# A vision tower on one core: bias and patch tail as full-height fp32r stacks, POOL's sums behind two waits, the loop written out

## The edit

The patch tail, fp32 with 48 rows before, becomes two fp32r products of 112 rows: the weights hold the high part in rows 0 to 47 and the low part in rows 64 to 111, and the data stand twice, once as a high part (written by ScalarE, `tail_high`) and once as a low part (written by POOL, `tail_low`). Both are made a group or two ahead; the tail of the first group is loaded first of all. The bias product, fp32 with 9 rows before, becomes one fp32r product of 128 rows, with the biases as high and low parts in a stack; the count matrix is written twice by VectorE and transposed at 128 columns. POOL's sums of expert products wait until z of the current group is normalised (the first two) and until the queries of the next group are (the last two). VectorE's final addition (`output`) moves behind the first row maximum. The groups of all engines but SyncE are written out. The scratch for dynamic DMA is set to 2048.

```diff
-        def groups(engine, body):
-            body(0, 0)
-            body(1, 1)
-            with engine.Fori(2, GROUPS - 3, 2) as g:
-                body(g, 0)
-                body(g + 1, 1)
-            body(GROUPS - 2, 0)
-            body(GROUPS - 1, 1)
+        def groups(body):
+            for g in range(GROUPS):
+                body(g, g % 2)
...
# SyncE
             def load_x(g):
+                if isinstance(g, int) and g == 0:
+                    load_tail(0)
                 for i, (a, b) in enumerate(PIECES):
...
-                need(sp, acc_full, g - 1)
+                if not (isinstance(g, int) and g == 0):
+                    load_tail(g)
+
+            def load_tail(g):
+                need(sp, xtlo_done, g - 1)
                 src = A["x_tail"][bass.ds(g, 1), :, :].rearrange("g p t -> (g p) t")
                 sp.dma_start(x_tail[:, :], src).then_inc(x_in[-1].sem, 16)
# TensorE
-                        need(pe, x_in[-1], g)
-                        mm(acc[:, :], w_patch_tail[:, :], x_tail[:, :], start=False, stop=True)\
+                        need(pe, xtlo_done, g)
+                        mm(acc[:, :], w_tail[:, :], x_tail_hi[:, :], start=False, stop=False)
+                        mm(acc[:, :], w_tail[:, :], x_tail_lo[:, :], start=False, stop=True)\
                             .then_inc(acc_full.sem, 1)
...
-                    last = nc.tensor.transpose(count_bank(g)[0:EXPERTS + 1, ...], count[0:rows, t, :], ident[0:rows, 0:rows])
+                    last = nc.tensor.transpose(count_bank(g)[0:BIAS_ROWS, ...], count[0:rows, t, :], ident[0:rows, 0:rows])
...
-                    mm(dst, out_bias[:, :], count_t[:, 0:n], start=False, stop=True).then_inc(sht_full.sem, 1)
+                    mm(dst, bias_s[:, :], count_t[:, 0:n], start=False, stop=True).then_inc(sht_full.sem, 1)
# ScalarE
+            def tail_high(g):
+                need(act, x_in[-1], g)
+                need(act, acc_full, g - 1)
+                go(x_tail_hi[:, :], x_tail[:, :]).then_inc(xthi_done.sem, 1)
...
+            tail_high(0)
             act.wait_ge(cpe.sem, 1)
             go(hn_cls_t[:, :], B1[:, 0:128]).then_inc(cact.sem, 1)
             natural(0, 0)
             normed_t(0)
+            tail_high(1)
...
                 if lean:
                     counts_out(g - 1, TOK)
+                else:
+                    tail_high(g + 2)
                 exps(g, 3)
# VectorE
-                v.tensor_tensor(cnt, e_row[...], bcast(g_sel[r, 0:T], EG), ALU.mult).then_inc(count_done.sem, 1)
+                for first in (0, EXPERTS + 1):
+                    cnt = count[r, 0:T, first:first + EXPERTS].rearrange("p t (a e) -> p t a e", e=EG)
+                    v.tensor_tensor(cnt, e_row[...], bcast(g_sel[r, 0:T], EG), ALU.mult).then_inc(count_done.sem, 1)
...
-                if last and has_last(g - 1):
-                    output(g - 2, TILES, 128)
                 if last:
                     hidden_mul(g - 1, 2, TOK)
                     hidden_mul(g - 1, 3, TOK)
                 row_maxes(g, 0)
+                if last and has_last(g - 1):
+                    output(g - 2, TILES, 128)
# POOL
+            def tail_low(g):
+                need(pool, xthi_done, g)
+                need(pool, acc_full, g - 1)
+                q.tensor_tensor(x_tail_lo[:, :], x_tail[:, :], x_tail_hi[:, :].bitcast(F32), ALU.subtract)\
+                    .then_inc(xtlo_done.sem, 1)
+
+            tail_low(0)
             q.memset(neg_half[:, :], -0.5).then_inc(pool_init.sem, 1)
...
             norm_scale1(0)
+            tail_low(1)
             pool.wait_ge(cdve.sem, 11)
...
                 class_value(g, 0)
+                if has_patch(g):
+                    tail_low(g + 2)
                 class_value(g, 1)
                 if nxt:
                     norm_scale1(g + 1)
                 norm_scale2(g, TILES, 128)
+                need(pool, z_done, g)
+                if last:
+                    expert_sum(g - 1, 0, 128)
                 if last and nxt:
-                    for t in range(TILES - 1):
-                        expert_sum(g - 1, t, 128)
-                elif last:
-                    expert_sum(g - 1, 0, 128)
+                    expert_sum(g - 1, 1, 128)
                 z_low(g, TOK)
+                if nxt:
+                    need(pool, qn_done, g + 1)
                 if last and nxt:
-                    expert_sum(g - 1, TILES - 1, 128)
+                    expert_sum(g - 1, 2, 128)
+                    expert_sum(g - 1, 3, 128)
```

More of the change, by code:

```diff
@@ L48 @@
 NGATE = 2 + EXPERTS
+BIAS_ROWS = 128
+TAIL_ROWS = 64 + NTAIL
 ATTN_EPS = 1e-6
@@ L55 @@
 C_ID, C_PAR, C_TRI, C_THR, C_HROW, C_HMASK, C_PMASK = 0, 128, 130, 146, 150, 158, 286
-C_HEAD = 302
-NCONST = 310
+C_HEAD, C_BIAS = 302, 310
+NCONST = 312
 V_POS, V_TOK_B, V_BK, V_BV, V_SCALE, V_BIAS = NCONST, NCONST + 64, NCONST + 65, NCONST + 66, NCONST + 67, NCONST + 68
@@ L75, in shape_constants @@
     c[:, C_HEAD:C_HEAD + HEADS] = (p[:, None] // DH) == np.arange(HEADS)
+    c[:, C_BIAS] = np.where(p <= EXPERTS, 1, -1)
+    c[:, C_BIAS + 1] = p > EXPERTS
     return c
@@ L109, in vit_tower @@
         w_patch = sb("w_patch", [128, NMAIN, D])
-        w_patch_tail = sb("w_patch_tail", [NTAIL, D])
+        w_patch_tail = sb("w_patch_tail", [TAIL_ROWS, D])
+        w_tail = sb("w_tail", [TAIL_ROWS, D], F32R)
         bq_row = sb("bq_row", [128, D])
@@ L118, in vit_tower @@
         w_eout_hi = sb("w_eout_hi", [128, HC, EXPERTS, D], F32R)
-        out_bias = sb("out_bias", [EXPERTS + 1, D])
+        out_bias = sb("out_bias", [BIAS_ROWS, D])
+        bias_s = sb("bias_s", [BIAS_ROWS, D], F32R)
+        bias_hi = sb("bias_hi", [BIAS_ROWS, D], F32R)
+        bias_own = sb("bias_own", [BIAS_ROWS, 2, D])
         w_attn = sb("w_attn", [128, 4, D])
@@ L128, in vit_tower @@
         x_main = sb("x_main", [128, NMAIN, TOK])
-        x_tail = sb("x_tail", [NTAIL, TOK])
+        x_tail = sb("x_tail", [TAIL_ROWS, TOK])
+        x_tail_hi = sb("x_tail_hi", [TAIL_ROWS, TOK], F32R)
+        x_tail_lo = sb("x_tail_lo", [TAIL_ROWS, TOK], F32R)
         h_t = [sb(f"h_t{i}", [128, TOK]) for i in range(2)]
@@ L181, in vit_tower @@
         e_top = sb("e_top", [128, TILES * 2, EG])
-        count = sb("count", [128, TILES, EXPERTS + 1])
+        count = sb("count", [128, TILES, BIAS_ROWS])
         e_keep = sb("e_keep", [128, TILES, EXPERTS])
@@ L186, in vit_tower @@
         comb = sb("comb", [128, TILES, EXPERTS])
-        count_t = sb("count_t", [EXPERTS + 1, TOK])
+        count_t = sb("count_t", [BIAS_ROWS, TOK], F32R)
         silu = [sb(f"silu{i}", [128, TOK]) for i in range(2)]
@@ L246, in vit_tower @@
         x_used = ev("x_used", len(PIECES))
+        xthi_done, xtlo_done, wt_done = ev("xthi_done"), ev("xtlo_done"), ev("wt_done", 0)
         stored = ev("stored", 32)
@@ L272, in vit_tower @@
         g_full, shift_done, rexp_done = ev("g_full"), ev("shift_done"), ev("rexp_done")
-        route_step, comb_done, count_done = ev("route_step", 17), ev("comb_done"), ev("count_done")
+        route_step, comb_done, count_done = ev("route_step", 17), ev("comb_done"), ev("count_done", 2)
         cnt_full, cnt_done = ev("cnt_full"), ev("cnt_done")
@@ L576, in counts @@
                 for t in range(tiles):
-                    last = nc.tensor.transpose(count_bank(g)[0:EXPERTS + 1, t * 128:t * 128 + rows], count[0:rows, t, :],
+                    last = nc.tensor.transpose(count_bank(g)[0:BIAS_ROWS, t * 128:t * 128 + rows], count[0:rows, t, :],
                                                ident[0:rows, 0:rows])
@@ L670, in _ @@
             patch(0, 0, NMAIN)
-            pe.wait_ge(w_first.sem, FIRST)
+            pe.wait_ge(wt_done.sem, 2)
             patch(0, NMAIN, NMAIN + 1)
@@ L724, in body @@
                     gates(0, TILES, 128)
-                    pe.wait_ge(wlo_done.sem, 4)
+                    pe.wait_ge(wlo_done.sem, 6)
                 if last:
@@ L804, in body @@
                     expert(g - 1, 7, 128)
-            groups(pe, body)
+            groups(body)
             L = GROUPS - 1
@@ L935, in counts_out @@
                 need(act, cnt_full, g)
-                go(count_t[:, 0:n], count_bank(g)[0:EXPERTS + 1, 0:n]).then_inc(cnt_done.sem, 1)
+                go(count_t[:, 0:n], count_bank(g)[0:BIAS_ROWS, 0:n]).then_inc(cnt_done.sem, 1)
             def shared_out(g, n):
@@ L961, in weights_high @@
                         .then_inc(whi_done.sem, 1)
+                go(bias_hi[:, :], out_bias[:, :]).then_inc(whi_done.sem, 1)
+                go(bias_own[:, 0, :], out_bias[:, :], scale=const[0:BIAS_ROWS, C_BIAS + 1:C_BIAS + 2]).then_inc(whi_done.sem, 1)
             def class_columns():
@@ L1031, in body @@
                     z_out(g, TOK)
-            groups(act, body)
+            groups(body)
             L = GROUPS - 1
@@ L1235, in choose @@
```

(44 more changed lines are left out.)

## The program it belongs to

```python
patches = X.reshape(B, C, 8, 28, 8, 28).transpose(0, 2, 4, 1, 3, 5).reshape(B, 64, 2352)
tokens = einsum('bpi,hi->bph', patches, W) + b            # 2352 -> 128
h = concatenate([class_token, tokens], axis=1) * pos_embed
q, k, v = relu(x @ Wq.T + bq), relu(x @ Wk.T + bk), x @ Wv.T + bv   # x = layernorm(h), 8 heads of 16
attn = softmax(einsum('bhnd,bhmd->bhnm', q, k) / (k.sum(-1, keepdims=True) + 1e-6))
h = h + (einsum('bhnm,bhmd->bhnd', attn, v) merged) @ Wo.T + bo
# feed-forward on flat = layernorm(layernorm(h)) * ln_scale + ln_bias
out_shared = swiglu(flat @ shared_in_w.T) @ shared_out_w.T + shared_out_b
g_idx = argmax(flat @ group_gate_w.T + group_bias)        # 2 groups of 4 experts
topv, topi = top_k(softmax(e_logits of the group + expert_bias), 2), renormalised
routed = cnt @ expert_out_bias                            # cnt: 1 for each of the two experts chosen
for e in range(8):
    routed += comb[:, e:e+1] * (swiglu(flat @ expert_in_w.T) @ expert_out_weight[e].T)
h = h + out_shared + routed
```

## Where the time went without the edit

| | before |
|---|---|
| median of 3 runs | 526.9 us |
| profiled execution, its time | 527.09 us |
| its span | 525.1 us |
| granted TensorE clock, mean of the span | 0.949 |
| TensorE busy | 478.2 us (91%) |
| VectorE busy | 319.8 us (61%) |
| ScalarE busy | 184.6 us (35%) |
| POOL busy | 174.1 us (33%) |
| data moved by DMA | 44.71 MB, mean 85 GB/s |

### Its profile

How to read it: one execution, slowest core, us unless ns; L and a number is a source line. 1 busy time by engine, 2 the same in 40 slices (tenths; PEclk the granted TensorE clock), 3 DMA queues, 4 the chain that set the end, 5 groups by cost and what they waited for, 6 DMA issues and landing times.

```text
span 525.1 us, 7237 instructions
## 1 busy us (share of the span) xinstructions
PE 478.2 (91%) x2322; PEld 322.8 (61%) x2322; DVE 319.8 (61%) x869; ACT 184.6 (35%) x342; POOL 174.1 (33%) x213
## 2 busy tenths in 40 slices
PE   5999996999999999999999999999968797898974
PEld 2355555855775577656765577557756575687562
DVE  0043346365877577675767586758667758764672
ACT  0026214541174225621463127322842273223120
POOL 6012301220371118311641155204721552137054
PEclk9989996799999999999999999999989896989788
DMA  8996570046004520253015400000000010000001
GB/s 336 353 413 216 189 218 30 0 134 223 13 1 141 171 79 2 82 179 127 1 41 180 166 0 20 0 0 0 20 2 0 1 21 1 0 2 2 20 0 22
DMA packets 14413, 44.71 MB, mean 85 GB/s; under 512 B 1721, under 2 KB 7090, under 8 KB 14386
## 3 DMA queue, kind: packets, MB, share of 16 engines
q1 hardware_dynamic: 12882, 42.39, 24.3%
q10 hardware_dynamic: 1504, 1.99, 1.1%
HBM read 42.24 MB, written 2.13 MB: 85 GB/s over the span
## 4 chain that ended last, share of the span: by engine, by line
PE 68%; DVE 15%; issue 7%; POOL 4%; DMA 3%; SPq 3%; ACT 1%; DVEq 0%; POOLq 0%
PE acc L421 22%; PE O L511 5%; PE B L407 4%; PE scores L485 4%; DMA x_main<-in_x_main 3%; DVE z_nat L1085 2%; SPq L385 2%; PE B L464 2%; PE C L588 2%; PE B L450 2%; PE C L562 2%; PE B L445 2%; PE C L563 2%; PE scores L623 1%; PE C L564 1%
## 5 line engine op out<-in xcount | busy, mean ns | idle before, releaser
L421 PE MATMUL acc<-x_main,w_patch 128*128 128x512 f32 x288 | 140.2, 616 | 6.6 <-DMA w_patch<-in_w_patch 6.0
L421 PEld LDWEIGHTS acc<-x_main,w_patch 128*128 128x128 f32 x288 | 51.4, 194 | 51.6 <-issue 41.7
L1572 POOL TENSOR_TENSOR prod<-prod 128x512 f32<-128x512 f32 (+1 forms) x33 | 42.7, 1294 | 18.8 <-DVE prod L1298 18.8
L511 PEld LDWEIGHTS O<-v_bd,probs_t 128*128 128x128 f32 x256 | 32.8, 195 | 23.0 <-ACT probs_t L844 11.6
L844 ACT ACTIVATE probs<-shift 128x512 f32<-128x512 f32 x32 | 20.2, 630 | 74.0 <-DVE shift L1137 74.0
L1565 POOL TENSOR_TENSOR hidden_lo<-silu,hidden_hi 128x512 fp32r<-128x512 f32 (+1 forms) x18 | 20.9, 1163 | 76.0 <-ACT hidden_hi L844 75.9
L511 PE MATMUL O<-v_bd,probs_t 128*128 128x64 f32 (+1 forms) x256 | 34.9, 280 | 4.9 <-ACT probs_t L844 4.9
L1133 DVE TENSOR_REDUCE row_max<-scores 128x8 f32<-128x520 f32 x32 | 22.3, 698 | 22.1 <-PE scores L485 21.9
L844 ACT ACTIVATE probs_t<-B 128x512 f32<-128x512 f32 x32 | 19.0, 594 | 43.8 <-PE B L407 43.2
L1534 POOL TENSOR_TENSOR p_cls<-exp_cls,row_rec 128x16 f32<-128x16 f32 x16 | 3.5, 222 | 91.1 <-DVE row_rec L1153 91.1
L1298 DVE TENSOR_TENSOR prod<-scores,comb 128x512 f32<-128x512 f32 (+1 forms) x33 | 22.5, 683 | 17.0 <-POOL routed L1579 13.2
(11 more groups left out here) (251 smaller groups left out, 1009.4 us busy)
## 6 DMA issues: line engine op xcount, KB each, us to landing
x_main<-in_x_main SPq DMA_DIRECT2D x48, 768.0 KB, 4.3
out_tokens<-y_out SPq DMA_DIRECT2D x16, 128.0 KB, 2.5
w_patch<-in_w_patch ACTq DMA_DIRECT2D x6, 192.0 KB, 9.9
prod<-in_w_eout SPq DMA_DIRECT2D x2, 512.0 KB
x_tail<-in_x_tail SPq DMA_DIRECT2D x8, 96.0 KB, 3.5
silu<-in_w_in SPq DMA_DIRECT2D x2, 256.0 KB
hidden<-in_rows ACTq DMA_DIRECT2D x1, 256.0 KB, 15.8
w_attn<-in_w_attn ACTq DMA_DIRECT2D x1, 256.0 KB, 17.2
```

The source lines that it names most:

```text
L421: last = mm(acc[:, :], w_patch[:, j, :], x_main[:, j, :], start=(j == 0), stop=False)
L511: last = mm(O[:, c:c + 64].rearrange("p (b c) -> p b c", b=2), probs_t[p % 2][:, hp * 128:(hp + 1) * 128], pair, start=True, stop=True)
L1572: q.tensor_tensor(p[r, 0, :], p[r, 0, :], p[r, 1, :], ALU.add).then_inc(tree1_done.sem, 1)
```

## Forecast, written ahead of the run

TensorE was taken to bound groups 2 to 5, with VectorE also in group 7's chain. Products -5.5 - 2, z in groups 1 to 5 -2.5, groups 6, 7 and queries -4, loading +1.5: -12.5 us, or 514.4 us, range 507 to 521.

## Timing with the edit

The kernel now needs 2.6% less time.

The changed kernel takes 513.96 us (median of four runs, 509.42 to 518.55) against 527.11 us before (four runs, 526.65 to 529.51): a ratio of 0.9737, 95% interval 0.9682 to 0.9791. It is faster by 2.6%. One of the four executions, the one of 518.55 us, counts as slow and is left out of the ratio. The profiled execution took 513.66 us, its span is 511.9 us, and its mean granted TensorE clock is 0.938 (0.949 before).

A forecast was written before the change was run, and what follows sets the result against it.

The forecast's parts named there:

- TensorE bounds groups 2 to 5: Groups 2 to 5: TensorE is busy for 54.28 of 55 us, so what leaves its queue shortens each group.
- The products, 1.1 us per group: Tail and bias products on TensorE: fp32r passes save 1.1 us per group, 5.5 us over groups 1 to 5, about 2 elsewhere.
- z, at most TensorE's idle 0.7 us per group: z normalisations, groups 1 to 5: 1.8 us shorter, gaining only TensorE's wait, at most 0.7 us each, say 2.5 in all.
- Groups 6 and 7 and the queries, 4 us: Shorter z normalisation gains about 1.5 us in each of groups 6 and 7; the query normalisation gives another 1 us.
- Loading at the start, -1.5 us: Start: more tail and bias bytes to load, and ScalarE and POOL waiting for the second tail, cost about 1.5 us.
- The written-out loop, nothing: Writing out the loop over the groups was counted as no gain and no loss.
- the strongest way to a slower kernel: Later POOL sums delay weighing of expert products; TensorE waits some 3 us in six groups: 538.9 us; slower given 0.05.

## Review

### Why the time was right and several of its terms were not

**The main cause.** Two parts of the change, each worth about 1.3 us of the 2.7 us that a full group (one of groups 2 to 5, from one key product to the next) lost. The fp32r products took 1.8 us off TensorE's queue, and POOL's sums, held back until z, the normalised input of the feed-forward net, is done, cut the four normalisations of z from 2.92 to 1.11 us, so that TensorE no longer stands waiting for z. With POOL's sums put back a group took 53.81 us and the kernel 519.73 us; with the old products put back 53.90 us and 519.36 us; with both parts 52.46 us and 513.96 us; before 55.15 us and 526.9 us. The written-out loop keeps that gain: with the hardware loop put back the kernel took 521.08 us (one run). The total of 13 us comes from groups 1 to 6 (15.8 us), less 2.8 us at the end. The moved final addition and the setting of the DMA scratch were not run alone.

**TensorE bounds groups 2 to 5.** Right for the kernel before, where it was busy for 54.4 us of each 55.2. After it is not the only bound: a bias product of 18 rows instead of 128 cost TensorE 0.39 us more per group, and groups 3 to 5 stayed at 52.46 us (one run). The stretch from 405 to 460 us that the forecast read as group 7 holds the last 15.7 us of group 6 too, since the key product of group 7 starts at 420.69 us.

**The products, 1.1 us per group.** Right in kind and too small by 0.7 us: 1.8 us by the starts. The prediction priced the two products alone, and from each one's start to the next product they gave 0.50 us (tail) and 0.42 us (bias). The rest lies in the neighbours: the product ahead of the tail gives way after 0.36 us instead of 0.53, the one behind it after 0.86 instead of 0.96, and around the bias the whole stretch fell from 2.34 to 1.32 us. Of the bias's 1.02 us, 0.39 is the height: with 18 rows in fp32r the stretch was 1.71 us. For the tail no run parts height from type. The Trainium skill, "TensorEngine Tiling (Array Packing)", section Key Properties, says that "changing tiling mode (not just tile) drains the TensorE". The 0.39 us for 18 rows in place of 128 would fit that, but the traces don't record the mode.

**z, at most TensorE's idle 0.7 us per group.** Wrong in the step that takes idle time of before as a cap, for two reasons. The wait cost about 1.0 us by the starts, more than shows as idle, so with the old products kept POOL's waits and the written-out loop gave 1.25 us. And with the new products and the old sums TensorE reaches z's transposes earlier and waits longer, 1.86 us from one start to the next instead of 1.04, and is idle for 1.56 us of the group. Taking that wait away is then worth 1.35 us per group, twice the cap. The mechanism itself was read rightly. The Trainium skill, "SBUF — State Buffer", section Who interferes with whom, says that POOL shares a port pair with VectorE's two-port operations and that the one that comes second blocks; the trace agrees: POOL's sum started 0.06 us ahead of the normalisations (197.13 and 197.19 us), and these stretched from 1.11 to 2.92 us while POOL's 1.28 us sum was not slowed.

**Groups 6 and 7 and the queries, 4 us.** Group 6 fell by 2.45 us, products included; there TensorE had waited 1.75 us for z and no longer does. Group 7 gained nothing: its queue has the class values and two experts ahead of z's transposes, and with the wait left out in that group z took 2.90 us again while the stretch from its key product to the end took 107.26 us (107.23 with it). The query normalisation fell from 1.34 to 0.69 us on average, but TensorE had feed-forward products to do meanwhile.

**Loading at the start, -1.5 us.** The first patch product came 1.25 us later (7.25 against 6.00 us), but group 1's key product came at 86.40 us against 86.69: later waits took it up.

**The written-out loop, nothing.** Wrong. With the loop put back the group that follows the jump took 57.20 us, since VectorE stood still for 2.42 us just ahead of the query addition that TensorE waits for; the other groups took up to 0.24 us more. The chain from z over two sums and two weighings to that addition is what POOL's waits had lengthened, which the prediction had named as the strongest way to a slower kernel, at 3 us per group; with the loop written out TensorE waits 0.37 us per group for it.

**The sum.** 514.4 us was forecast and 513.96 measured because the errors cancelled, which is luck: groups 1 to 5 gave 13.3 us where 8 were forecast, the start cost nothing instead of 1.5, and the end, from group 6 on, lost 0.4 us where the forecast had 6 us to gain. That end is the term most wrong, and neither part helped there: from group 6 on it took 156.0 us before, 156.4 after, 155.1 with the sums put back and 155.3 with the old products (one trace each).

**What stays open.** In the last stretch, from the key product of group 7, the granted clock averaged 0.85 against 0.88 before, and TensorE was busy for 86.6 us against 85.1 although it had less to do. An fp32r product there steps by 0.43 us at a granted 0.50, the lower level of 1.2 GHz, and by 0.23 us at full clock. Three traces with all of the new products and sums in groups 1 to 6 took 107.2 to 107.4 us; the one trace of before took 104.4. With the old products and POOL's waits the stretch took 107.3 us as well, and with the new products and the old sums 105.4, so it seems to go with POOL's waits rather than with the products. Why, and how much of it is chance, the runs don't settle.

### What to carry to other kernels

Don't cap the gain of a shorter wait by the idle time of the engine that waits: by the starts of its instructions the wait was longer than the idle time shown, and if the same change also shortens that engine's work, the wait grows by part of what the work loses. Run each half alone as well: here 1.34 and 1.25 us add up to nearly the 2.7 us together, but by coincidence: the combination is spared 0.8 us of longer waiting for z, pays 0.4 us of waiting for the queries, and counts the written-out loop's 0.2 us once instead of twice. Price a product of odd height by the starts of its neighbours and not by its own duration. When a side engine is held back, follow its result to the next product of the main engine, and keep whatever may stall (here a loop's jump) off that path.

### What the runs showed of the hardware

A jump back of a hardware loop cost VectorE 2.42 us of standing still in the new kernel and nothing visible in the old one, with the same two rounds (one trace of each). The Trainium skill, "Runtime: NRT & Kernel Launch", section Instruction fetch mechanics, says that a taken branch out of the fetched window waits for the fetch of its target; the 2.42 us in the trace, in which VectorE waited for nothing else that shows, fit that. Why the old kernel's jump shows no such stop stays open; no run here looked at the fetch alone.

A product of 18 rows in fp32r was not cheaper than one of 128 rows: with its neighbours it took 1.71 us against 1.32 at the same granted clock.
